# Context bytes read as 16-bit words with a zero high byte, and the zero point moved into the row mean

**Trace summary.** One profiled execution on the slowest core, in us unless ns is written; L12 is line 12 of the kernel. 1 busy time (PEld: TensorE's weight loads), 2 busy tenths in 40 slices (PEclk: granted clock), 3 DMA queues, 4 the chain that ended last, 5 costly groups with the idle time before them and its releaser, 6 DMA issues.

```text
span 1061.7 us, 13921 instructions
## 1 busy us (share of the span) xinstructions
PE 960.8 (90%) x5060; PEld 454.3 (43%) x5060; DVE 640.9 (60%) x941; ACT 340.3 (32%) x332; POOL 183.2 (17%) x102
## 2 busy tenths in 40 slices
PE   1689999698896758979999999999999999999998
PEld 1344444244344325634444444444444444444443
DVE  7786662795996599868755354345354353443433
ACT  4767675776752153422201101101011011011000
POOL 0014232663332376700000000000000000000000
PEclk9799999898998888989999999999999999999999
DMA  8867864555531100102301201112021021010000
GB/s 300 316 218 271 292 230 160 177 181 177 180 137 41 33 7 1 53 38 74 115 30 60 69 30 59 42 47 69 20 69 59 30 69 59 30 59 30 20 30 30
DMA packets 32499, 103.80 MB, mean 98 GB/s; under 512 B 5584, under 2 KB 5584, under 8 KB 30288
## 3 DMA queue, kind: packets, MB, share of 16 engines
q1 hardware_dynamic: 32336, 103.32, 28.0%
q0 software_dynamic: 128, 0.02, 0.1%
HBM read 86.53 MB, written 16.79 MB: 97 GB/s over the span
## 4 chain that ended last, share of the span: by engine, by line
PE 70%; DVE 12%; issue 9%; POOL 4%; ACT 4%; DVEq 1%; DMA 1%; POOLq 0%; ACTq 0%; SPq 0%
PE ps L1319 19%; PE ps L1320 19%; PE ps L1321 19%; PE ps L1180 12%; DVE XY L842 4%; POOL acc L412 4%; DVE RX L837 2%; DVE XY L796 2%; DVE XY L778 1%; DVE bnst L730 1%; PE ps L1163 1%; ACT XY L481 1%; PE ps L1206 1%; ACT RX L508 1%; DVE RX L806 1%
## 5 line engine op out<-in xcount | busy, mean ns | idle before, releaser
L1319 PE MATMUL ps<-XY,R 128*128 128x512 f16 x1024 | 391.3, 382 | 18.6 <-DVE R L969 16.4
L1320 PE MATMUL ps<-XY,R 128*128 128x512 f16 x1024 | 391.2, 382 | 0.0
L1321 PE MATMUL ps<-XY,R 128*128 128x512 f16 x1024 | 390.9, 382 | 0.0
L673 ACT ACTIVATE acc<-ps,rsel,osc 128x512 f32<-128x512 f32 x63 | 48.6, 777 | 472.7 <-PE ps L1321 438.6
L1114 DVE TENSOR_TENSOR acc<-acc,RQ 128x512 f32<-128x512 f32 x63 | 43.4, 689 | 242.4 <-ACT acc L673 242.4
L1319 PEld LDWEIGHTS ps<-XY,R 128*128 128x128 f16 x1024 | 101.0, 99 | 140.3 <-issue 13.0
L1321 PEld LDWEIGHTS ps<-XY,R 128*128 128x128 f16 x1024 | 100.9, 98 | 122.8 <-issue 3.5
L1320 PEld LDWEIGHTS ps<-XY,R 128*128 128x128 f16 x1024 | 100.7, 98 | 119.7 <-issue 3.2
L1180 PE MATMUL ps<-R,RQ 128*128 128x512 f16 x512 | 116.9, 388 | 20.9 <-ACT RQ L489 12.7
L368 POOL PARTITION_ALL_REDUCE wst<-wst x16 | 8.5, 533 | 505.0 <-DVE wst L965 469.3
L1180 PEld LDWEIGHTS ps<-R,RQ 128*128 128x128 f16 x512 | 50.2, 100 | 87.7 <-DVE XY L778 19.0
(11 more groups left out here) (155 smaller groups left out, 897.9 us busy)
## 6 DMA issues: line engine op xcount, KB each, us to landing
RC<-in_ctx_t SPq DMA_DIRECT2D x64, 512.0 KB, 4.3
XY<-in_x SPq DMA_DIRECT2D x16, 1024.0 KB, 7.7
XY<-in_xT SPq DMA_DIRECT2D x32, 512.0 KB, 5.3
out_t<-RQ SPq DMA_DIRECT2D x64, 256.0 KB, 2.1
RC<-in_w_t SPq DMA_DIRECT2D x8, 1024.0 KB, 5.0
R<-in_w_t SPq DMA_DIRECT2D x8, 1024.0 KB, 6.1
RX<-row_stats SPq DMA_DIRECT2D x1, 2048.0 KB, 7.1
RX<-in_cent_t SPq DMA_DIRECT2D x1, 512.0 KB, 4.3
```

The costliest lines, as they stand in the source:

```text
L673: act.activation(t_out[g % 2], ps[banks[s][g]][:, :], ACT.Identity, scale=osc[:, s, :], bias=bcol(o)).then_inc(masked_ready, 1)
L1319: pe.matmul(acc, w_hi[s][:, k, :], hi, start=(k == 0), stop=False)
L1320: pe.matmul(acc, w_hi[s][:, k, :], lo, start=False, stop=False)
L1321: return pe.matmul(acc, w_lo[s][:, k, :], hi, start=False, stop=(k == NK - 1))
```

**Timings so far.**

- median of 3 runs: 1064.71 us (1061.15 to 1066.05)
- profiled execution: 1063.5 us, span 1061.7 us
- TensorE matmul busy: 960.8 us, 90% of the span
- DVE busy: 640.9 us, 60%
- ScalarE busy: 340.3 us, 32%
- GpSimd busy: 183.2 us, 17%
- line 489, ScalarE, uint8 to f16, 128x1024: 64 times, 1134 to 1137 ns each
- line 496, ScalarE, f32 to uint8, 128x1024: 43 times, 1228 ns each
- line 770, DVE, f32 to uint8, 128x1024: 21 times, 813 ns each

**Reference program.**

```python
def fake_quant(x, scale, zp):            # 8-bit grid
    q = clip(round(x / scale + zp), 0, 255)
    return (q - zp) * scale

x = x + matmul(fake_quant(layernorm(x), s1, z1), fake_quant(ctx, s2, z2))

n = layernorm(x)
dots = softmax(n @ centroids.T / 0.1)    # 64 clusters
hits = dots > 0.01
query_sel, cluster_sel = any(hits, axis=1), any(hits, axis=0)
row_sel = cluster_sel[assignments]
x = x + where(query_sel[:, None] & row_sel[None, :], n @ weight.T + bias, 0)
```

**Modification.** The rounding writes its bytes straight into the low bytes of the 16-bit words that the matmul reads as f16. The high bytes are set to zero once at the start, so a word with byte q has the f16 value q times 2^-24; DVE multiplies by 2^24 when it adds the group to the residual. The pass from uint8 to f16 is gone, and with it the subtraction of the context's zero point. That share is the same for every column of a row: -s1 s2 z2 times the sum of the row of q1. It drops out of everything that is centred, and is added only to the mean that is saved for the rebuilt residual. The sums of q1 rows are taken on TensorE (`query_sums`, 256 one-column matmuls between batch 0 and batch 1), and the mean is also formed as a column (`mean`, eight f32 one-column matmuls more for each batch), to which DVE adds the shift. The branch for fractional zero points, not taken here, is shorter.

```diff
+        q2_low = [b.rearrange("p (s k n e) -> p s k n e", s=2, k=NK, e=2)[:, s, :, :, 0]
+                  for b in (RQ[:, :], RX[:, 2 * D * 2:]) for s in range(2)]
...
                 for h in range(2):
 
-                    wait(sp, cu8_ready[h], T)
+                    wait(sp, q2_ready[h], T)
                     sp.dma_start(ctx_f[h], ctx_all[T, h]).then_inc(c_in[h], 16)
...
             load_xT(1, 0, 0)
 
+            sp.wait_ge(sums_ready, 2)
+
...
             pool.memset(ident[:, :], 0.0).then_inc(consts, 1)
+            pool.memset(RQ[:, 0:4 * D].bitcast(F32), 0.0).then_inc(low_zero, 1)
+            pool.memset(RX[:, 4 * D:].bitcast(F32), 0.0).then_inc(low_zero, 1)
...
                 wait(pool, stats_saved, 32 * b)
-                pool.wait_ge(mu_ready, GB * (b + 1))
-                pool.dma_start(stats_dram[0:1, b * MB:(b + 1) * MB], MR[0:1, :]).then_inc(stats_saved, 16)
+                pool.wait_ge(true_ready, b + 1)
+                pool.dma_start(stats_dram[0, b * MB:(b + 1) * MB].rearrange("(t p) -> p t", p=P), true_mean[:, :],
+                               allow_slow_non_contiguous=True).then_inc(stats_saved, 16)
...
-            def dequant_ctx(T, slot, free):
-
-                for h in range(2):
-                    wait(act, cu8_ready[h], T + 1)
-                    if h == 0:
-                        wait(act, attn_ready, free)
-                    act.activation(q2[slot][:, KH * h:KH * (h + 1), :], cu[h], ACT.Identity, bias=col(NZI2)).then_inc(q2_ready, 1)
-
-            def quant_ctx(T, halves=(0, 1)):
+            def quant_ctx(T, slot, free, halves=(1,)):
 
                 for h in halves:
                     act.wait_ge(c_in[h], 16 * (T + 1))
-                    wait(act, q2_ready, 2 * T - 1 + h)
-                    act.activation(cu[h], ctx_f[h], ACT.Identity, scale=col(INV_S2), bias=par[:, 3:4]).then_inc(cu8_ready[h], 1)
+                    if h == halves[0]:
+                        wait(act, attn_ready, free)
+                    act.activation(q2_low[slot][:, KH * h:KH * (h + 1), :], ctx_f[h], ACT.Identity,
+                                   scale=col(INV_S2), bias=par[:, 3:4]).then_inc(q2_ready[h], 1)
...
-            def quant_ctx(T, halves=(0,)):
+            def quant_ctx(T, slot, free, halves=(0,)):
 
                 for h in halves:
                     dve.wait_ge(c_in[h], 16 * (T + 1))
-                    wait(dve, q2_ready, 2 * T - 1 + h)
-                    dve.tensor_scalar(cu[h], ctx_f[h], col(INV_S2), par[:, 3:4], ALU.mult, ALU.add).then_inc(cu8_ready[h], 1)
+                    if h == halves[0]:
+                        wait(dve, attn_ready, free)
+                    dve.tensor_scalar(q2_low[slot][:, KH * h:KH * (h + 1), :], ctx_f[h], col(INV_S2), par[:, 3:4],
+                                      ALU.mult, ALU.add).then_inc(q2_ready[h], 1)
...
-                dve.scalar_tensor_tensor(out=yv, in0=ps[bank][:, :], scalar=col(S12), in1=yv,
+                dve.scalar_tensor_tensor(out=yv, in0=ps[bank][:, :], scalar=col(S12T), in1=yv,
                                          op0=ALU.mult, op1=ALU.add).then_inc(y_ready, 1)
...
+            def sum_shift():
+
+                dve.wait_ge(sums_ready, 2)
+                dve.tensor_scalar(shift[:, :, :].rearrange("p b t -> p (b t)"), ps[6][:, 0:2 * MT], col(NZS), col(NZSD),
+                                  ALU.mult, ALU.add).then_inc(shift_step, 1)
+
+            def mean_column(b, bank, c):
+
+                dve.wait_ge(mcol_ready, b + 1)
+                if b == 0:
+                    dve.wait_ge(shift_step, 1)
+                wait(dve, stats_saved, 32 * b)
+                dve.tensor_tensor(true_mean[:, :], ps[bank][:, c:c + MT], shift[:, b, :], ALU.add).then_inc(true_ready, 1)
...
+            sum_shift()
+            mean_column(0, 7, 0)
             dve.wait_ge(mu_ready, GB)
...
             low_w(0, 0)
+            mean_column(1, 3, 0)
             dve.wait_ge(mu_ready, 2 * GB)
...
+            def query_sums(b):
+
+                for t in range(MT):
+                    for k in range(NK):
+                        last = pe.matmul(ps[6][:, b * MT + t:b * MT + t + 1], q1T(b, k)[:, t * P:(t + 1) * P], ones16[:, 0:1],
+                                         start=(k == 0), stop=(k == NK - 1))
+                last.then_inc(sums_ready, 1)
+
-            def mean(b):
+            def mean(b, bank, c):
 
                 pe.wait_ge(acc_ready, NT * (b + 1))
                 for g in range(GB):
                     pe.matmul(ps[4 + g][:, :], onesN[:, :], accs[b][:, g * G:(g + 1) * G], start=True, stop=True).then_inc(mean_ready, 1)
+                for t in range(MT):
+                    last = pe.matmul(ps[bank][:, c + t:c + t + 1], accs[b][:, t * P:(t + 1) * P], onesN[:, 0:1], start=True, stop=True)
+                last.then_inc(mcol_ready, 1)
...
-                attention(1, 0, 0, 0, frac, between=lambda: mean(0))
+                for b in range(2):
+                    query_sums(b)
+                attention(1, 0, 0, 0, frac, between=lambda: mean(0, 7, 0))
...
-            logits0(mid=lambda: mean(1))
+            logits0(mid=lambda: mean(1, 3, 0))
...
+            pe.wait_ge(true_ready, 2)
             dense(1, 1, mid={NK // 2: lambda: variance(1), NK - 5: lambda: inverse_rows(1),
                              NK - 1: lambda: query_rows0(0)})
```

More of the change, by code:

```diff
@@ L96, in bass_xattn_ffn @@
         ctx_f = [RC[:, h, :].bitcast(F32).rearrange("p (k n) -> p k n", k=KH) for h in range(2)]
-        cu = [cu8[:, h, :].rearrange("p (k n) -> p k n", k=KH) for h in range(2)]
         q2_a = RQ[:, :].bitcast(F16).rearrange("p (s k n) -> p s k n", s=2, k=NK)
@@ L154, in bass_xattn_ffn @@
         sst = sb("sst", [P, 3, MT], F32)
+        shift = sb("shift", [P, 2, MT], F32)
+        true_mean = sb("true_mean", [P, MT], F32)
         qsel = sb("qsel", [P, B * MT], F32)
@@ L174, in bass_xattn_ffn @@
             sem(n) for n in "stat_step var_ready root_ready rstd_step inv_ready u8_ready xq_ready tp_ready q1_ready".split()]
-        cu8_ready0, cu8_ready1, q2_ready, attn_ready, y_ready, acc_ready = [
-            sem(n) for n in "cu8_ready0 cu8_ready1 q2_ready attn_ready y_ready acc_ready".split()]
-        cu8_ready = [cu8_ready0, cu8_ready1]
+        q2_ready0, q2_ready1, attn_ready, y_ready, acc_ready = [
+            sem(n) for n in "q2_ready0 q2_ready1 attn_ready y_ready acc_ready".split()]
+        q2_ready = [q2_ready0, q2_ready1]
         (mean_ready, mu_ready, xc_ready, sq_ready, accv_ready, accp_ready, varp_ready, std_ready, vt_ready, vroot_ready, r_step, rdiag_ready, rb_ready, rrow_ready, xn_ready, hi_ready,
@@ L190, in bass_xattn_ffn @@
         waited = sem("waited")
+        low_zero, sums_ready, shift_step, mcol_ready, true_ready = [
+            sem(n) for n in "low_zero sums_ready shift_step mcol_ready true_ready".split()]
         dense_ready, masked_ready, y_step, select_step, final_step, osc_ready = [
@@ L221, in bass_xattn_ffn @@
         INV_S1, INV_S2, S12, NZI1, NZI2, D1, D2, SCRATCH = range(8)
+        S12T, NZS, NZSD = 10, 11, 12
         def wait(eng, s, value):
@@ L316, in _ @@
             for h in range(2):
-                wait(sp, cu8_ready[h], T_ALL)
+                wait(sp, q2_ready[h], T_ALL)
             sp.dma_start(w_f[0], w_t[0]).then_inc(w_in[0], 16)
@@ L538, in _ @@
             for j in range(PEEL):
-                if 0 < j < PEEL - 1:
-                    dequant_ctx(j, j, 0)
                 to_f16(2 * j, 0)
                 to_f16(2 * j + 1, 1)
-                if j == 0:
-                    dequant_ctx(j, j, 0)
                 place_q1T(0, 2 * j, 2 * j, 0)
-                if j == PEEL - 2:
-                    dequant_ctx(j + 1, j + 1, 0)
                 if j % 2 == 0:
@@ L565, in step0 @@
                         T = 2 * i + 2 + p
-                        quant_ctx(T, halves=(1,))
-                        dequant_ctx(T, (2 * s + 2 + p) % 4, group_no(0, T - 4, 1) + (not peeled))
+                        quant_ctx(T, (2 * s + 2 + p) % 4, group_no(0, T - 4, 1) + (not peeled))
                     if p == 0:
@@ L573, in _ @@
             to_f16(MT, 0)
-            quant_ctx(PEEL, halves=(1,))
+            quant_ctx(PEEL, 0, group_no(0, 0, 1))
             root(MT + 1, 1)
-            dequant_ctx(PEEL, 0, group_no(0, 0, 1))
             step0(1, 1, peeled=True)
@@ L583, in _ @@
             place_q1T(1, 2 * MT - 1, MT - 1, 1)
-            quant_ctx(NT + 1)
-            dequant_ctx(NT + 1, 1, group_no(0, NT - 3, 1))
+            quant_ctx(NT + 1, 1, group_no(0, NT - 3, 1), halves=(0, 1))
             act.wait_ge(cscale_step, 4)
@@ L595, in next_ctx @@
             def next_ctx(n, p):
-                quant_ctx(NT + n)
-                dequant_ctx(NT + n, p, GB * (NT + n - 1))
+                quant_ctx(NT + n, p, GB * (NT + n - 1), halves=(0, 1))
             def highs0(i, p):
@@ L720, in _ @@
             link(dve.tensor_tensor(col(S12), par[:, 0:1], par[:, 2:3], ALU.mult))
```

(25 more changed lines are left out.)

**Outcome.** Run time went up by 1.1%.

The changed kernel took 1075.59 us, the median of 4 runs (1074.3 to 1078.26), beside 1065.38 us (1061.15 to 1067.18) before: a ratio of 1.0111, 95% interval 1.0089 to 1.0133. It is slower. The forecast was 1066 us, within 1054 to 1079, slower by over 0.5% the likeliest case.

What follows compares the result with a forecast made beforehand. It took TensorE, back to back, to bound batch 0 after start-up, and DVE batch 1's first half. Start-up -4, turn +7.5 and first half -2 gave +1.5 us on 1064.7, so 1066 us, between 1054 and 1079.

Steps and rivals of the forecast that it cites:

- Start-up: Before batch 0's back-to-back TensorE work: ScalarE's context conversions, 2.17 and 2.19 us, leave the chain; counted as -4 us.
- slow strided bytes: At start-up: DVE, writing every second byte, may slow from its 0.8 us.
- The turn to batch 1: End of batch 0 to DVE's centring: added TensorE work moves centring from 183.87 to 187.3, +7.5 us beyond the start-up gain.
- First half of batch 1: ScalarE loses 2.2 us per tile, DVE stays the limit; -2 us where DVE and GpSimd waited for ScalarE.
- Second half: Second half of batch 1: DVE is busy 19.52 of 20 us, so no gain.
- dense part: The part running to the end of the kernel: unchanged.
- The second turn: The second column form, 3 us, hides behind the weight scaling.
- a fall of the clock under the sums: One-column matmuls may lower the granted clock; sums then take up to twice 14.2 us, time near 1078 us.

**Why the prediction was right, and where its terms were not.**

**The main cause.** The change made the kernel slower by 1.1% (1.0089 to 1.0133), about 11 us, and more than half of that is the store of the mean, which the forecast left out of its sum. The saved mean now has the zero point's share, exists only as a column, and goes to DRAM as 1024 single elements (10.2 us to landing) instead of one row of 4 KB (1.9 us). The store stands just ahead of GpSimd's first add of squares, where GpSimd is idle for a change of operation in any case: 6.97 us before, 15.83 after. With the row form put back (and the zero point's share left out) the kernel took 1069.14 us instead of 1075.59 and the idle time was 7.53 us; with the scattered store put behind the first four adds it took 1071.13 us and the idle time was 6.95; with the scattered store issued from ScalarE's queue it took 1075.96 us and the idle time was 16.04. So the scattered store costs most of this time by meeting that change of operation, whoever issues it. The add is on the path: the sums of squares wait for all sixteen. The store holds up other transfers too: the context load issued behind it moved 60 packets in 7 us, beside 423 in 6 us before the change. That was not on the path here, but ScalarE waited 3.33 us for such a load where the store had been moved. What holds them up is open; the store's own packets were through by 192 us, it landed at 198.8, and the add began at 207.72. That GpSimd waits there for its code is an inference; the profile says only "issue", and that it is before the first operation of a new kind.

The Trainium skill, in "GPSIMD Engine Reference", section 2.1 "Instruction dispatch", says that the first call of a freshly loaded kernel on GpSimd pays about 6 us for loading its code, with no instruction in the profile. The gaps of 5.7 to 8.7 us ahead of the maxima and adds with no scattered store before them are near that size, but they come back at each change of operation and not at a first call alone. A wait of 16 us beside a scattered store is not stated there, and the traces show it.

**Start-up, forecast -4 us.** The step read the conversions off the chain and did not price the two new memsets. The conversions did go, and in the two traces with the memsets out of the way batch 0 ended 2.6 and 2.9 us earlier than before: sign right, size near. But the memsets stand ahead of the identity and the constants that ScalarE's first square root waits for. affine_select slipped from 8.81 us to 16.18, by more than the 3.5 us of the memsets, because the idle time before it grew from 7.88 to 11.75 us; DVE then waited and the first attention matmul slipped from 39.10 to 43.92. Moving the memsets behind the constants gained 1.4 us in the median by itself (not separable from noise) and 2.4 to 3.0 us with the row store in place. By the end of batch 0 the term was +4.5 us in this trace and -0.4 to +5.0 in the five traces with the same start, instead of -4. Which part of the range an execution gets was not explained. Fear of slow strided bytes was needless: DVE's rounding took 812 ns at the median, 807 before.

**The turn to batch 1, forecast +7.5 us with the start-up gain kept.** The forecast laid the sums of q1, the first group, the means and their column form end to end on TensorE. Measured from the end of batch 0 to the first centring: 15.91 us, 15.76 before, so +0.1. The path after the change was the forecast one: the sums with their pauses (7.4 us), the first group (4.99), the means (1.72), the column form (1.68) and 0.1 on DVE, which had waited 2.59 us for the column form. Two sizes were wrong. The 256 sums were put at 14.2 us by transposes of 128 columns; with one column they took 6.6 us, 26 ns each. The column form was put at 3.15 us and took 1.68.

And a wait was missed that gave TensorE slack: before the change the means were ready at 173.57 us and not used until 182.54, since ScalarE and DVE stand in order behind the centroid maximum, which GpSimd delivered at 180.6. The page of before did show it, as 8.66 us of "issue". After the change the maximum came 9.7 us after the end of batch 0 instead of 12.5 ("issue" of 5.84 us), so the work on TensorE ended last, by 2.59 us. With 16 sums instead of 256 the "issue" was 8.21 us again, centring began 15.8 us after the end of batch 0, and the time was 1075.0 us against 1075.59. So the sums cost nothing that these runs can separate, though a saving of 2 us would hide in them; the forecast 7.5 would not. That the two ways come out equal is luck. Why the maximum comes sooner beside the sums was not tested; the DMA engines were busy for 0.86 and 0.42 of 172 to 176 and 176 to 180 us before, 0.47 and 0.01 after, for one load now waits for the sums.

**First half of batch 1, forecast -2 us.** DVE as the limit was right, the -2 us was not: pairs of adds on GpSimd start 8.3 us apart in both kernels (218.89, 227.18; 230.22, 238.52), though ScalarE is busy 8.8 us in two such rounds instead of 12.9. The saving of 64.5 us of ScalarE time bought nothing there. The stage grew by 6.7 us all the same, by the main cause.

**Second half, dense part, forecast no change.** Right: 73.15 and 73.20 us, then 662.4 and 663.2. The second turn, forecast as hidden, grew by 2.5 us, of which 2.0 is the second gap beside the second scattered store.

**The whole.** 1066 was forecast and 1075.6 measured, inside the range, with slower by over 0.5% as the likeliest case. That the time fell there is luck: the forecast direction came from a term that turned out nil (the turn), and the loss from two that were not in the sum, the scattered store and the memsets. The side of the range that held it was reserved for a fall of the clock under the sums. The clock did fall, to 0.79 over that stage from 1.00, and the first group after the sums took 4.99 us instead of 3.45; but the sums took 6.6 us and not twice 14.2, and the stage did not grow.

**Open.** With both causes removed the kernel is still 0.21% (0.11 to 0.31) slower than before, about 2 us. The first half of batch 1 is 67.5 us there by the trace, 65.6 before; what makes it so was not tried. The trace cannot place the rest, for it is of the shortest execution of that kernel (1061.83 us, median 1066.15).

**What to carry to other kernels.**

When a pass is taken out of an engine that has slack, look at what the change adds on the quiet engines: a memset ahead of constants and a store that becomes scattered cost more here than 256 one-column matmuls. Read the idle time marked "issue" on GpSimd as a place to protect: keep small-element stores, and anything that constants wait for, away from it. Size a new block of matmuls by rows with as many columns, and ask when its result is first used before adding it to the path.

**What the runs showed of the hardware that was not expected.**

- A scattered store of 1024 single elements, landing in 10.2 us, stretched GpSimd's idle time at a change of operation from 7 to 16 us, from GpSimd's queue (15.83) and from ScalarE's (16.04) alike. It held up other transfers too: the context load behind it moved 60 packets in 7 us (40 from ScalarE's queue), 423 in 6 us where the store was one row of 4 KB.
- A weight tile and a one-column matmul cost 26 ns (256 in 6.6 us), though the profile gives each weight load 95 to 104 ns; sixteen pairs with 128 columns took 0.89 us, 56 ns each.
- During the one-column matmuls the granted clock fell: 0.79 over the 15.9 us from the end of batch 0, 1.00 in the same stage before and 1.00 with 16 sums instead of 256. That is a mixture of the 1.2 and 2.4 GHz levels: 1.00 from 172 to 176 us, 0.51 to 180, 0.63 to 184, then 1.00 again, though TensorE was busy for 15.35 us of the 15.9.
- Rounding f32 to uint8 with one byte of gap between results costs the same as without: 812 and 807 ns on DVE, 1231 and 1228 on ScalarE, for 128x1024.
